# Cross attention with a second pass of scores, keys on partitions, and one order table per engine

### What does this kernel compute?

```python
q = (jnp.einsum('bld,ed->ble', x, Wq) + bq).reshape(b, l, h, dh)
kv = (jnp.einsum('bmc,ec->bme', y, Wkv) + bkv).reshape(b, m, h, 2 * dh)
k, v = (kv[..., :dh], kv[..., dh:])
scale = 1.0 / jnp.sqrt(jnp.asarray(dh, x.dtype))
att = jax.nn.softmax(jnp.einsum('blhd,bmhd->blmh', q, k) * scale, axis=2)
out = jnp.einsum('blmh,bmhd->blhd', att, v).reshape(b, l, d)
return jnp.einsum('bld,ed->ble', out, Wo) + bo
```

### What was edited?

Cross attention first takes all 32 steps of scores for the minima alone, through four banks. The minima are split into three bf16 parts, turned once, and kept as `mxt`. Then 20 items follow, five for each of four groups of heads: the scores are computed a second time with keys on partitions and 512 queries in a row, a second matmul into the same bank subtracts the extremum, and one exponential writes the turned probabilities straight to where the value matmuls read them. The fifth item of a group holds the 26 remaining keys of its four heads, in four groups of 32 partitions. The sums come from matmuls with a mask, into a bank of their own, beside the value matmuls. The transposes of probabilities, their copies and GpSimd's part are gone. The stacks are loaded in two halves, where they came in four quarters. In all blocks of two strands, each engine has a table of its own that says how many pieces of which strand come next, and the strands are cut at more places; the stages of those blocks otherwise keep their instructions.

```diff
-    restmask = colmask * (p[:, None, None] // RB == p[None, None, :] // 32)
+    headrow = (p[:, None] // RB == np.arange(HG)[None, :])
+    restmask = colmask * np.repeat(headrow, 32, 1)[:, None, :] * (p % RB < MR)[:, None, None]
+    minus = -1.0 * ((p[:, None] % RB == np.arange(NH)[None, :]) & (p[:, None] < 3 * RB))
...
+def weave(turns, programs):
+
+    for who, count in turns:
+        for _ in range(count):
+            next(programs[who], None)
+    for program in programs:
+        for _ in program:
+            pass
+
+
+def run_block(nc, turns, *stages):
 
     with nc.Block(no_gpsimd_drain=True) as block:
         @block.tensor
         def _(eng):
-            weave(order, *[stage["tensor"](eng) for stage in stages])
+            weave(turns.get("tensor", ()), [stage["tensor"](eng) for stage in stages])
 
         @block.scalar
         def _(eng):
-            weave(order, *[stage["scalar"](eng) for stage in stages])
+            weave(turns.get("scalar", ()), [stage["scalar"](eng) for stage in stages])
 
...
 STEPS = [(j, qp, g) for j in range(HG) for qp in range(2) for g in range(4)]
 NSTEP = len(STEPS)
...
+ITEMS = [(j, g) for j in range(HG) for g in range(5)]
+NITEM = len(ITEMS)
+PARTED = 3 * RB
+B_SEMS = ("qf kf qs ks kept j0 j2 proj vp bo pad sc mn mh mt mx st p pv re ot out " + norm_names("cx"))
 def cross_tiles(nc, stack, tag):
     def sb(name, shape, dt=F32):
         return stack.enter_context(nc.sbuf_tensor(f"{tag}_{name}", shape, dt))
     tiles = {"L": norm_tiles(nc, stack, tag)}
-    for name, shape in (("qf", [P, S]), ("kf", [P, M]), ("vp", [P, HG, P]), ("vr", [P, HG, P]), ("bo", [P, 1]),
-                        ("mn", [P, NSTEP, 2]), ("p", [P, 4, 2, MP]), ("pr", [P, 2, 2, HG, RB]), ("pt", [P, 2, HG, S]),
-                        ("ptr", [P, 2, S]), ("rs", [P, T, NH]), ("rex", [P, T, P])):
+    for name, shape in (("qf", [P, S]), ("kf", [P, MP]), ("vp", [P, HG, P]), ("vr", [P, HG, P]), ("bo", [P, 1]),
+                        ("mn", [P, T, NH]), ("pt", [P, 2, 5, S])):
         tiles[name] = sb(name, shape)
-    for name, shape in (("qparts", [P, 3, S]), ("kparts", [P, 3, M]), ("qs", [ROWS, NH, S]), ("ks", [ROWS, NH, M])):
+    for name, shape in (("qparts", [P, 3, S]), ("kparts", [P, 3, MP]), ("qs", [ROWS, NH, S]), ("ks", [ROWS, NH, MP]),
+                        ("mparts", [P, T, 3, RB]), ("mxt", [PARTED, S]), ("minus", [PARTED, NH]), ("identb", [P, P])):
         tiles[name] = sb(name, shape, BF16)
     return tiles
 
 
...
+def stack_halves(eng, s, parts, stacks, dram):
+
+    qs, ks = stacks
+    for i, sem in enumerate(("qs", "ks")):
+        eng.wait_ge(s[sem], SPLIT_STEPS)
+        eng.dma_start(dram[i].rearrange("a p t -> p a t"), parts[i][:, :, :]).then_inc(s["kept"], 16)
+    eng.wait_ge(s["kept"], 32)
+    nq, nk, heads = qs.shape[2], ks.shape[2], NH // 2
+    for j in range(0, HG, 2):
+        at = HG * j
+        for b in range(3):
+            eng.dma_start(ks[3 * DH * b:3 * DH * (b + 1), at:at + heads, :],
+                          bass.AP(dram[1].tensor, at * nk + b * P * nk, [[0, 3], [NH * nk, DH], [1, heads * nk]]))\
+               .then_inc(s[f"j{j}"], 16)
+        eng.dma_start(qs[:, at:at + heads, :],
+                      bass.AP(dram[0].tensor, at * nq, [[0, 3], [NH * nq, 3 * DH], [1, heads * nq]]))\
+           .then_inc(s[f"j{j}"], 16)
...
+                eng.wait_ge(s["mn"], n - 3)
             for i in range(2):
                 t = 2 * qp + i
-                mm = eng.matmul(ps[:, SC[n % 2], i * M:(i + 1) * M], qs[:, HG * j + g, t * P:(t + 1) * P],
-                                ks[:, HG * j + g, :], start=True, stop=True)
+                mm = eng.matmul(ps[:, n % 4, i * M:(i + 1) * M], qs[:, HG * j + g, t * P:(t + 1) * P],
+                                ks[:, HG * j + g, 0:M], start=True, stop=True)
             mm.then_inc(s["sc"], 1)
 
...
+        def turned_scores(i):
+            j, g = ITEMS[i]
+            if i == 0:
+                eng.wait_ge(s["mx"], 1)
+            if i >= 2:
+                eng.wait_ge(s["p"], i - 1)
+            if g < 4:
+                h = HG * j + g
+                eng.matmul(ps[:, i % 2, :], ks[:, h, 0:P], qs[:, h, :], start=True, stop=False)
+                mm = eng.matmul(ps[:, i % 2, :], minus[:, h:h + 1].to_broadcast([PARTED, P]), mxt[:, :],
+                                start=False, stop=True)
+            else:
+                for g_ in range(4):
+                    h, rows = HG * j + g_, slice(RB * g_, RB * (g_ + 1))
+                    eng.matmul(ps[rows, i % 2, :], ks[:, h, P:MP], qs[:, h, :], start=True, stop=False)
+                    mm = eng.matmul(ps[rows, i % 2, :], minus[:, h:h + 1].to_broadcast([PARTED, RB]), mxt[:, :],
+                                    start=False, stop=True)
+            mm.then_inc(s["st"], 1)
 
         def values(j):
...
+            eng.wait_ge(s["p"], 5 * j + 5)
+            for bank, mask in ((VALUES, vp), (SUMS, K["colmask"])):
+                for g in range(4):
+                    rows = slice(RB * g, RB * (g + 1))
+                    eng.matmul(ps[rows, bank, :], mask[:, j, rows], pt[:, j % 2, g, :], start=(j == 0), stop=False,
+                               skip_group_check=True)
+            for bank, mask in ((VALUES, vr), (SUMS, K["restmask"])):
+                mm = eng.matmul(ps[:, bank, :], mask[:, j, :], pt[:, j % 2, 4, :], start=False, stop=(j == HG - 1),
+                                skip_group_check=True)
+            mm.then_inc(s["pv"], 1)
+
+        eng.matmul(ps[:, 1, 0:MP], K["x0_wk"][:, :], ctx[:, 0:MP], start=True, stop=True).then_inc(s["proj"], 1)
         eng.matmul(ps[:, 0, :], K["x0_wq"][:, :], X[:, :], start=True, stop=True).then_inc(s["proj"], 1)
-        eng.matmul(ps[:, 1, 0:M], K["x0_wk"][:, :], ctx[:, 0:M], start=True, stop=True).then_inc(s["proj"], 1)
         eng.matmul(ps[:, 2, 0:P], ctx[:, 0:P], K["x0_wv"][:, :], start=True, stop=True)
         eng.matmul(ps[:, 2, P:P + 1], K["x0_wo"][:, :], K["x0_bv"], start=True, stop=True).then_inc(s["proj"], 1)
         for g in range(4):
             mm = eng.matmul(ps[32 * g:32 * g + 32, 3, 0:P], ctx[:, P:MP], K["x0_wv"][:, :], start=True, stop=True)
         mm.then_inc(s["proj"], 1)
...
+        for k in range(NSTEP // 4):
+            for n in range(4 * k, 4 * k + 4):
+                yield
+                scores(n)
+        yield
+        eng.wait_ge(s["mn"], NSTEP)
+        eng.wait_ge(s["mh"], 4)
+        eng.wait_ge(s["pad"], 3)
+        for t in range(T):
+            mm = eng.matmul(ps[0:PARTED, 0, t * P:(t + 1) * P], mparts[:, t, :, :].rearrange("p a h -> p (a h)"),
+                            identb[:, :], start=True, stop=True)
+        mm.then_inc(s["mt"], 1)
+        for i in range(NITEM + 2):
+            yield
+            if i == 0:
+                turned_scores(0)
+            if i + 1 < NITEM:
+                yield
+                turned_scores(i + 1)
+            if i % 5 == 1 and i > 1:
+                yield
+                values(i // 5 - 1)
         for h in range(2):
+            yield
             eng.wait_ge(s["ot"], h + 1)
-            if h == 0:
-                eng.wait_ge(s["ptr"], 2 * NSTEP // 4)
             eng.matmul(ps[:, h, 0:LN_HALF], K["x0_wo"][:, :], ot[:, h * LN_HALF:(h + 1) * LN_HALF],
                        start=True, stop=True).then_inc(s["out"], 1)
-        yield CROSS_AT["in"]
+        yield
         norm_turn(eng, ps, post)
-        yield CROSS_AT["apply"]
+        yield
         norm_return(eng, ps, post)
 
...
     def scalar(eng):
...
+        eng.wait_ge(s["proj"], 1)
+        eng.activation(kf[:, :], ps[:, 1, 0:MP], ACT.Identity, bias=K["x0_bk"]).then_inc(s["kf"], 1)
+        yield
         eng.wait_ge(s["kf"], 1)
         split_scalar(eng, parts[1], kf, s["ks"])
...
+        yield
+        eng.wait_ge(s["mt"], 1)
+        eng.activation(mxt[:, :], ps[0:PARTED, 0, :], ACT.Copy).then_inc(s["mx"], 1)
+        for i, (j, g) in enumerate(ITEMS):
+            yield
+            eng.wait_ge(s["st"], i + 1)
             if j >= 2:
                 eng.wait_ge(s["pv"], j - 1)
-            eng.tensor_copy(pt[:, j % 2, g:g + 2, qp * 2 * P:(qp + 1) * 2 * P],
-                            ps[:, TURN_BANK, :].rearrange("p (g q) -> p g q", g=2)).then_inc(s["pt"], 1)
-
-        yield CROSS_AT["proj"]
-        eng.wait_ge(s["proj"], 1)
+            eng.activation(pt[:, j % 2, g, :], ps[:, i % 2, :], ACT.Exp, scale=-1.0).then_inc(s["p"], 1)
+        yield
+        norm_root(eng, post)
+        yield
+        norm_apply(eng, ps, post)
+        yield
+        norm_emit(eng, ps, post)
+
+    def gpsimd(eng):
+        eng.memset(mparts[:, :, :, :], 0.0).then_inc(s["pad"], 1)
+        eng.tensor_copy(identb[:, :], K["ident"]).then_inc(s["pad"], 1)
+        eng.tensor_copy(minus[:, :], K["minus"][0:PARTED, :]).then_inc(s["pad"], 1)
+        yield
+
+    def vector(eng):
+        eng.wait_ge(s["proj"], 2)
```

(191 more changed lines are left out.)

577 lines of the change are left out of this document (291 added, 286 removed), and 6 rows, old and new, of the table TURNS.

### Where does the old version spend its time?

How to read it: one execution, slowest core, us unless ns; L and a number is a source line. 1 busy time by engine, 2 the same in 40 slices (tenths; PEclk the granted TensorE clock), 3 DMA queues, 4 the chain that set the end, 5 groups by cost and what they waited for, 6 DMA issues and landing times. The chain is left out here.

```text
span 1800.6 us, 22911 instructions
## 1 busy us (share of the span) xinstructions
PE 1239.7 (69%) x7112; PEld 745.3 (41%) x7112; DVE 1091.6 (61%) x3528; ACT 866.2 (48%) x2157; POOL 186.4 (10%) x334
## 2 busy tenths in 40 slices
PE   4655859466868566594455596467786877778787
PEld 3533536344445344362233363343443343335332
DVE  5547459467467375495775394925765675576544
ACT  4246339474367463393753294224443632454333
POOL 2213100023000032001210000200110020002000
PEclk8667669777779578797566797678797889789888
DMA  2010010100020100112000122000000000000000
GB/s 92 7 46 1 24 52 33 28 26 1 30 78 7 47 1 24 45 40 73 27 1 25 47 86 80 1 1 14 1 1 7 14 0 0 20 0 0 6 1 6
DMA packets 35117, 44.59 MB, mean 25 GB/s; under 512 B 13874, under 2 KB 25508, under 8 KB 34614
## 3 DMA queue, kind: packets, MB, share of 16 engines
q1 hardware_dynamic: 34998, 43.18, 7.1%
HBM read 34.83 MB, written 8.34 MB: 24 GB/s over the span
## 5 line engine op out<-in xcount | busy, mean ns | idle before, releaser
L1397 ACT ACTIVATE a_p<-a_p,a_mn 128x512 f32<-128x512 f32 x192 | 136.8, 715 | 45.9 <-DVE a_mn L1426 45.7
L1426 DVE CUSTOM_DVE_ANT_0 a_p<-ps,nbias 128x512 f32<-128x512 f32 x192 | 125.8, 685 | 45.4 <-PE ps L1350 44.9
L1358 PE MATMUL ps<-k_small,a_p 128*128 128x128 f32 x768 | 121.7, 284 | 3.7 <-DVE a_pt L1326 2.5
L1358 PEld LDWEIGHTS ps<-k_small,a_p 128*128 128x128 f32 x768 | 94.2, 146 | 41.6 <-issue 16.6
L1350 PE MATMUL ps<-a_ks,a_qs 72*128 72x512 bf16 x192 | 76.9, 413 | 47.8 <-DMA a_qs<-q_parts 47.8
L2326 DVE TENSOR_TENSOR e_h<-e_h,e_g 128x512 f32<-128x512 f32 x64 | 44.0, 688 | 108.3 <-ACT e_g L2255 107.8
L1008 ACT ACTIVATE c_p<-ps,c_mn 128x154 f32<-128x154 f32 x192 | 72.7, 387 | 76.9 <-DVE c_mn L1039 75.0
L1039 DVE TENSOR_REDUCE c_mn<-ps 128x2 f32<-128x308 f32 x96 | 45.1, 475 | 89.7 <-PE ps L904 89.7
L2247 ACT ACTIVATE e_h<-ps,k_cols 128x512 f32<-128x512 f32 x64 | 44.0, 687 | 95.9 <-PE ps L2166 87.2
L904 PE MATMUL ps<-c_ks,c_qs 72*128 72x154 bf16 x192 | 35.5, 280 | 66.5 <-DMA c_qs<-cross_q_parts 31.8
L923 PE MATMUL ps<-k_small,c_p 128*128 128x128 f32 x192 | 50.0, 354 | 37.1 <-DVE c_pt L1047 32.1
(11 more groups left out here) (594 smaller groups left out, 3308.3 us busy)
## 6 DMA issues: line engine op xcount, KB each, us to landing
c_qs<-cross_q_parts SPq DMA_DIRECT2D x12, 288.0 KB
a_ks<-k_parts SPq DMA_DIRECT2D x36, 96.0 KB
a_qs<-q_parts SPq DMA_DIRECT2D x12, 288.0 KB
k_fwd<-in_fwd SPq DMA_DIRECT2D x1, 2048.0 KB, 7.5
k_inv<-in_inv SPq DMA_DIRECT2D x1, 2048.0 KB, 8.1
c_pt<-in_experts SPq DMA_DIRECT2D x6, 258.0 KB, 3.1
c_pt<-in_experts SPq DMA_DIRECT2D x6, 256.0 KB, 3.5
xin<-in_x SPq DMA_DIRECT2D x5, 256.0 KB, 5.7
```

What stands on the lines that cost most here:

```text
L1358: mm = eng.transpose(ps[:, 4 + n % 3, k * P:(k + 1) * P], p[:, n % 8, k * P:(k + 1) * P], K["ident"])
L1397: eng.activation(p[:, n % 8, :], p[:, n % 8, :], ACT.Exp, bias=mn[:, n:n + 1], scale=-1.0, accum_out=rs[:, t, h:h + 1]).then_inc(s["p"], 1)
L1426: eng.tensor_tensor_reduce(p[:, n % 8, :], ps[:, g, :], K["nbias"][:, at:at + S], 1.0, 3.0e38, ALU.add, ALU.min, mn[:, n:n + 1]).then_inc( ...
```

### How long did it take before?

| what | value |
|---|---|
| time, median of 3 runs | 1797.26 us (1797.06 to 1803.16) |
| profiled execution, its own time | 1802.51 us |
| its span in the profile | 1800.6 us |
| granted TensorE clock, mean | 0.785 |
| TensorE (PE) busy | 1239.7 us, 69% |
| VectorE (DVE) busy | 1091.6 us, 61% |
| ScalarE (ACT) busy | 866.2 us, 48% |
| GpSimd (POOL) busy | 186.4 us, 10% |

### What did the forecast say?

The prediction took the latency of cross attention's ring through three engines as the bound: 72 us saved over four passes plus 20 us from tables in text and mixture blocks, 1797 - 92, about 1705 us, range 1645 to 1765.

### Faster or slower?

New time over old: 0.943, so faster.

The changed kernel takes 1698.9 us (median of 4 runs, 1693.8 to 1702.1), the kernel before 1800.2 us beside it: a ratio of 0.943, with a 95% interval of 0.939 to 0.947. The profiled span falls from 1800.6 to 1697.7 us.

What follows compares the result with a forecast made beforehand.

Steps and rivals of the forecast that it cites:

- latency bounds it: Cross attention beside the mixer or spectrum: a ring through three engines, not any engine's work, sets the first pass's 75 us.
- three waits around its ring: Cross attention, first pass: minima idle 30.0 us for scores, exponentials 25.4 us for minima, transposes 10.8 us for evacuations.
- Each pass saves 18 us, four save 72: Cross attention, three passes beside the mixer and one beside the spectrum: 18 us saved in each, 72 in all.
- the 57 forecast: Cross attention's stretch per pass: about 57 us after the change, from TensorE's 49 us plus the barrier between the score passes.
- ScalarE's load falls, as forecast: Cross attention, per pass: ScalarE's work falls by about 10 us, and more with the accumulator reads.
- stays near 49 us: Cross attention's stretch, per pass: TensorE's work stays near 49 us, with transposes removed and wide bf16 matmuls and sums added.
- The sums were to cost 5 to 6 us: Cross attention, per pass: the sums double the value matmuls, about 5 to 6 us, since four column groups overlap.
- I allow 20 us: Text and mixture blocks: reordering by tables per engine saves 20 us, an estimate without a row behind it.

### Why was the prediction right in its number and wrong in its reason?

The prediction said 1705 us, and 1698.9 us were measured. It got there by luck: two errors offset each other.

**The main cause is the order of the two strands, not the new cross attention.** Four combinations show it:

| | common order of slots | a table per engine |
|---|---|---|
| old cross attention | 1800.2 us (the kernel before) | 1659.9 us |
| new cross attention | 1811.0 us | 1692.2 us (tables made the same way), 1698.9 us (the change) |

Read down, the new cross attention costs 11 us in the common order (9 us by the ratio) and 32 us under tables that one list schedule made for both. Read across, tables are worth 140 us with the old cross attention and 112 to 119 us with the new one. Of that, 23.8 us fall in the text and mixture blocks: with these alone put back into the common order the changed kernel took 1722.7 us. The rest falls in the blocks of mixer and spectrum: with the old cross attention in both, the first load for the last self attention, which follows these blocks, starts 122.5 us earlier under tables (at 899.9 us, not 1022.4).

The clock is part of this. With the same instructions, TensorE was busy 1239.7 us in the common order, at a mean granted clock of 0.785, and 1194.8 us under tables, at 0.824. So the 140 us hold a share that came by way of the clock, which rose with the better order; no run holds the clock fixed, and the share is not shown.

**The step that failed: "latency bounds it".** The prediction saw no engine filled in the 75 us of cross attention, and three waits around its ring (30.0, 25.4 and 10.8 us), and took them for the price of a ring through three engines (scores on TensorE, their minimum on VectorE, exponentials on ScalarE). They were in the main the price of the order; and 10.9 of the 30.0 us was one wait for the first load, no step of the ring at all. The kernel before shows how, in the timeline of its first pass (start us, length us, engine, line and operation, idle before):

```profile
138.23 0.48 DVE L1039 TENSOR_REDUCE c_mn<-ps 128x2 f32<-128x308 f32 x1 [0.25 <-PE ps L904]
138.28 1.28 ACT L651 ACT_TABLE_LOAD   x1
...
139.57 0.63 ACT L651 ACTIVATE mix_ang<-mix_frac 128x512 f32<-128x512 f32 x1
...
140.11 0.61 ACT L652 ACTIVATE mix_co<-mix_frac 128x512 f32<-128x512 f32 x1
...
140.75 1.28 ACT L654 ACT_TABLE_LOAD   x1
...
142.04 1.06 ACT L654 ACTIVATE mix_zr<-mix_zr 128x1024 f32<-128x1024 f32 x1
143.11 1.28 ACT L1008 ACT_TABLE_LOAD   x1
144.41 0.39 ACT L1008 ACTIVATE c_p<-ps,c_mn 128x154 f32<-128x154 f32 x1
...
145.48 0.44 PE L904 MATMUL ps<-c_ks,c_qs 72*128 72x154 bf16 x2 [4.76 <-ACT c_ptr L988]
...
145.96 0.48 DVE L1039 TENSOR_REDUCE c_mn<-ps 128x2 f32<-128x308 f32 x1 [3.87 <-PE ps L904]
```

From 138.28 to 144.41 us ScalarE runs the mixer's sines and gate, with three table loads of 1.28 us (the last brings the exponential back), and after one more step the ring stands: TensorE's next scores wait 4.76 us, the next minimum 3.87 us. The waits view books both to cross attention's own instructions, since these end them. Undisturbed, the ring needs about 1.1 us a step (minima at 145.96, 146.87, 148.15 and 149.30 us), an estimated 36 us for 32 steps; the 32 minima of the pass took 66 us (111.0 to 177.0), and under tables 50 us (104.8 to 154.9). A better order brought the same ring's three waits down to 6.0, 9.6 and 4.3 us, and its stretch, from the first minimum to the sum with the residual, from 78.3 us (111.0 to 189.3) to 56.6 us (104.8 to 161.4). The Trainium skill's page "PSUM — Partial Sum Buffer" (Engine vs sequencer instructions) says that the queues of ScalarE, VectorE and GpSimd are strictly first in, first out, and that matmuls start and complete in program order. The trace agrees: cross attention's next exponential starts only behind the mixer's 6.1 us.

**"Each pass saves 18 us, four save 72": wrong in sign.** In the common order the new cross attention saved nothing (1811.0 us). Its first minimum comes at 117.6 us where the old one came at 111.0. With the change's tables its first stretch took 67.5 us, not the 57 forecast; the old one took 56.6 us under tables.

**ScalarE's load falls, as forecast, but it pays little.** ScalarE's busy time fell by 100 us over the program. With 76 exponentials put in beside its own, which keep ScalarE busy 35.8 us longer, the changed kernel lost only 8.5 us.

**TensorE's work "stays near 49 us": near for cross attention's own matmuls, too small for the sums, and not free.** TensorE is busy 60.2 us in the 68 us of the first pass, but the larger part of the rise is the mixer's, of which 110 matmuls fall into the stretch where 70 did. Added up by groups, which overlap, cross attention's own matmuls from the scores to the output projection took 45.3 us before (110 to 192 us) and 46.7 after (110 to 181 us), at granted clocks of 0.74 and 0.81. The sums were to cost 5 to 6 us, and cost 9.0 (4.9 + 4.1): the prediction doubled the value matmuls' four column groups and left out those of the remaining keys. And this work is on the path: without most of the sums the kernel took 1679.5 us, 19.4 us less. The change moved work from ScalarE, which had time to spare, to the engine that paces.

Over the whole program the new cross attention gives TensorE more to do in either order. By the pages it is busy 1239.7 us with the old one in the common order, and with the new one in the common order, the old one under tables and the new one under tables made the same way:

```profile
PE 1272.1 (70%) x7208; PEld 722.8 (40%) x7208; DVE 1064.5 (59%) x3480; ACT 782.6 (43%) x1651; POOL 153.3 (8%) x214
```

```profile
PE 1194.8 (72%) x7112; PEld 717.9 (43%) x7112; DVE 1089.4 (66%) x3528; ACT 860.3 (52%) x2153; POOL 192.5 (12%) x334
```

```profile
PE 1248.4 (74%) x7208; PEld 709.9 (42%) x7208; DVE 1071.4 (63%) x3480; ACT 784.7 (46%) x1653; POOL 151.8 (9%) x214
```

That is 32.4 us more in the common order and 53.6 us more under tables, there with a lower clock too (0.810 against 0.824). This fits the 11 and 32 us that the new cross attention costs; that they come from it is argued, not shown.

**The halved loads may cost time as well; that is not shown.** From the issue of the first queries to the first scores it takes 6.9 us in the run of the old cross attention under tables, with quarters (97.6 to 104.5), and 10.9 us in its twin with the new one and halves (101.8 to 112.7). Over three passes TensorE's score matmuls stood idle for that data, first with the old cross attention, then with the new (us, times):

```profile
  PE ps L914: 4.7, 3
```

```profile
  PE ps L938: 28.2, 6
```

But the kernel before, with quarters too, waited 31.8 us there in the common order, so the order decides much of this. No run has the quarters put back beside the new cross attention, so how much of the 32 us the halves make is open.

**The tables: "I allow 20 us" in the text and mixture blocks was right (23.8 us), and stopped short.** The same tables order the blocks of mixer and spectrum, and there they were given nothing. The two errors, 72 us for a cross attention that costs time and nothing for tables that bring the gain of the first half (79.5 us of the span), met near the measured time.

**What stays open.** No run separates tables of each engine's own from a better order common to all engines, or from the finer cuts of the strands. The run of the new cross attention in the common order rests on one choice of slot lengths, and the 32 us on one table for each cross attention; a better table for the new one is not excluded.

### What carries over to other kernels?

Where two strands share engines that run in order, a wait in one strand's ring may be the other strand's instructions, which the waits view doesn't name: look at the timeline of the engine that ends the wait, and ask what it ran before it did, ahead of any plan to shorten the ring. Measure what a ring step takes undisturbed (here 1.1 us, against 66 us for 32 steps). When a change has an algorithm and an order in it, run each with the old of the other: here the order, with the finer cuts, gave 140 us, and the algorithm took 32 of them back.

### What did the runs show of the hardware?

A reciprocal on VectorE from a bank is four times as long as a product of the same shape. By tile, in the changed kernel:

```profile
L1081 DVE RECIPROCAL c_norm_yt<-ps x6: 1747/1752/1758, 172.8 to 639.2; 128x256 f32<-128x256 f32 x6
L1083 DVE TENSOR_TENSOR c_qf<-ps,c_norm_yt x6: 424/424/425, 174.6 to 641.0; 128x256 f32<-128x256 f32 x6
```

1752 ns against 424 ns, twice at the end of each cross attention, where the old kernel took its reciprocals once, on 64 sums a partition (535 ns). The Trainium skill's page "VectorE: DVE Perf Modes" (First, the fixed hardware budget) has the reciprocal as an iterative division with a repeat count of 8. This trace shows the ratio of 4.1 in time, and not the count.
